# Rows of four heads' maxima on twelve partitions, sent through DRAM by three DMAs in place of eight, with maxima 88 tiles ahead in place of 80

### What is the reference?

```python
def _mha(q, k, v, wq, wk, wv, wo):          # one node of the cell, H = 8
    qh = (q @ wq).reshape(B, S, H, dh)
    kh = (k @ wk).reshape(B, S, H, dh)
    vh = (v @ wv).reshape(B, S, H, dh)
    scores = jnp.einsum('bqhd,bkhd->bhqk', qh, kh) / jnp.sqrt(dh)
    attn = jax.nn.softmax(scores, axis=-1)
    ctx = jnp.einsum('bhqk,bkhd->bqhd', attn, vh).reshape(B, S, d)
    return ctx @ wo

# rotary attention, 16 heads of 8
q, k = _rope(q, k)
attn = jax.nn.softmax(jnp.einsum('bhqd,bhkd->bhqk', q, k) * scale, axis=-1)
y = jnp.einsum('bhqk,bhkd->bhqd', attn, v)
```

### What was edited?

The three parts of the maxima of a group are stored so that a query tile's twelve rows (three parts of four heads) lie together, and one transposing matmul per query tile, four in all, takes the place of sixteen. The rows come out on partitions 0 to 11 in place of 0 to 2 of four strips. One DMA takes them to a buffer in DRAM, SyncE waits for it, and two DMAs bring them back into the two halves of `qst`, each for all four heads. The maxima run 88 tiles ahead in place of 80, and the rows job stands at step 23 of a group in place of 27.

```diff
--- before.py
+++ after.py
@@ -40,7 +40,8 @@
 HEADS = 4
 GROUP = 16 * HEADS
 STEPS = GROUP // 2
-LEAD = GROUP + 16
+LEAD = GROUP + 24
+ROWS_STEP = 23
 STACKS = 3
 M_ROW = 32
 M_ROWS = 3
@@ -130,7 +131,7 @@
             if first + i not in (0, ROT_GROUP):
                 self.jobs[i, 3] = ("fold", node, b)
             if not (self.last_of_kind and i == self.groups - 1):
-                self.jobs[i, 27] = ("rows", node, b)
+                self.jobs[i, ROWS_STEP] = ("rows", node, b)
         if kind == "nas":
             self.nas_jobs()
         else:
@@ -359,7 +360,7 @@
     neg_max = sb("neg_max", [P, 2, 16], F32)
     neg_rest = sb("neg_rest", [P, 2, 16], F32)
     zeros = sb("zeros", [P, 4], F32)
-    max_parts = sb("max_parts", [P, 2, 16, M_ROWS], BF16)
+    max_parts = sb("max_parts", [P, 2, M_ROWS * HEADS, QT], BF16)
     recip = sb("recip", [P, 16], F32)
 
     cos, sin = big[:, 2 * N:3 * N], big[:, 3 * N:4 * N]
@@ -397,6 +398,7 @@
 
 
     scratch = {x: nc.dram_tensor(f"parts_{x}", [2, P, N], F32, kind="Internal").ap() for x in "qk"}
+    rows_sent = nc.dram_tensor("rows_sent", [2, M_ROWS * HEADS, BLK], F32, kind="Internal").ap()
     nothing = nc.dram_tensor("nothing", [M_ROWS, BLK], F32, kind="Internal").ap()
 
     def rows_of(x, part, dim, heads, c0, c1):
@@ -416,7 +418,7 @@
         prep_full prep_free_0 prep_free_1 prep_free_2 prep_free_3 prep_parts_ready prep_sent_0 prep_sent_1
         prep_high_ready prep_sum_ready
         job_full job_read_act job_read_dve high_ready parts_ready parts_sent
-        heads_recip rot_sum_done max_rows_in
+        heads_recip rot_sum_done max_rows_out max_rows_in
         q_weights_in k_weights_in v_weights_in o_weights_in nas_k_in rot_k_in queries_in_0 queries_in_1
         low_cleared cell_turned cell_copied edges_ready gates_ready gates_copied low_turned low_copied hid_full hid_free
         mlp_full mlp_free pads_ready out_ready rot_swapped rot_high_ready out_in""".split()}
@@ -520,11 +522,12 @@
         def send_max_rows(group):
 
             sp.wait_ge(S["job_read_act"], ENDS[rows_jobs(group)][1])
-            for h in range(HEADS):
-                at = slot_at(group, h)
-                for row in (M_ROW, HALF + M_ROW):
-                    load(qst[row:row + M_ROWS, at:at + BLK].bitcast(F32), max_rows[STRIP * h:STRIP * h + M_ROWS, :],
-                         "max_rows_in")
+            load(rows_sent[group % 2], max_rows[0:M_ROWS * HEADS, :], "max_rows_out")
+            sp.wait_ge(S["max_rows_out"], 16 * (group + 1))
+            at = slot_at(group, 0)
+            for row in (M_ROW, HALF + M_ROW):
+                load(qst[row:row + M_ROWS, at:at + HEADS * BLK].bitcast(F32).rearrange("p (h n) -> p h n", n=BLK),
+                     rows_sent[group % 2].rearrange("(r h) n -> r h n", h=HEADS), "max_rows_in")
 
         def stage_keys(kind, node, at, source, semaphore=None):
 
@@ -634,7 +637,7 @@
                     wait_read(sp, jobs["k2"])
                     send_parts("k", SPLIT[jobs["k2"]])
                     stage_keys(kind, c + 1, b * KEYS, 0)
-                if (i, 27) in x.jobs:
+                if (i, ROWS_STEP) in x.jobs:
                     send_max_rows(g + 1)
 
             if kind == "nas" and x.last_of_kind:
@@ -659,17 +662,19 @@
         pool.memset(kst[0:M_ROWS, 0:BLK].bitcast(F32), 0.0).then_inc(S["nothing_made"], 1)
         pool.wait_ge(S["nothing_made"], 1)
 
-        def split_max(neg, out3, step_sem, done_sem, n, i):
-
+        def split_max(neg, out, step_sem, done_sem, n, i):
+
+            high, middle, low = (out[:, i, HEADS * r:HEADS * (r + 1), :].rearrange("p h t -> p (h t)")
+                                 for r in range(M_ROWS))
             none = zeros[:, 0:1].to_broadcast([P, 16])
-            pool.tensor_tensor(out3[:, i, :, 0], neg[:, i, :], none, ALU.add).then_inc(S[step_sem], 1)
+            pool.tensor_tensor(high, neg[:, i, :], none, ALU.add).then_inc(S[step_sem], 1)
             pool.wait_ge(S[step_sem], 3 * n + 1)
-            pool.tensor_tensor(neg_rest[:, i, :], neg[:, i, :], out3[:, i, :, 0], ALU.subtract).then_inc(S[step_sem], 1)
+            pool.tensor_tensor(neg_rest[:, i, :], neg[:, i, :], high, ALU.subtract).then_inc(S[step_sem], 1)
             pool.wait_ge(S[step_sem], 3 * n + 2)
-            pool.tensor_tensor(out3[:, i, :, 1], neg_rest[:, i, :], none, ALU.add) \
+            pool.tensor_tensor(middle, neg_rest[:, i, :], none, ALU.add) \
                 .then_inc(S[step_sem], 1)
             pool.wait_ge(S[step_sem], 3 * n + 3)
-            pool.tensor_tensor(out3[:, i, :, 2], neg_rest[:, i, :], out3[:, i, :, 1], ALU.subtract) \
+            pool.tensor_tensor(low, neg_rest[:, i, :], middle, ALU.subtract) \
                 .then_inc(S[done_sem], 1)
 
         def local_masks(t):
@@ -810,8 +815,8 @@
 
         def rows_copy(job, group):
             act.wait_ge(S["job_full"], job + 1)
-            need(act, S["max_rows_in"], 16 * 2 * HEADS * group)
-            act.activation(max_rows[0:P - STRIP + M_ROWS, :], job_bank(job)[0:P - STRIP + M_ROWS, :], ACT.Copy) \
+            need(act, S["max_rows_out"], 16 * group)
+            act.activation(max_rows[0:M_ROWS * HEADS, :], job_bank(job)[0:M_ROWS * HEADS, :], ACT.Copy) \
                 .then_inc(S["job_read_act"], 1)
 
         def turn_copy(job):
@@ -1108,9 +1113,8 @@
             pe.wait_ge(S["maxparts_ready"], g + 1)
             bank = start_job(job)
             for t in range(QT):
-                for h in range(HEADS):
-                    last = pe.matmul(bank[STRIP * h:STRIP * h + M_ROWS, t * P:(t + 1) * P],
-                                     max_parts[:, g % 2, QT * h + t, :], ident_b[:, :], start=True, stop=True)
+                last = pe.matmul(bank[0:M_ROWS * HEADS, t * P:(t + 1) * P], max_parts[:, g % 2, :, t], ident_b[:, :],
+                                 start=True, stop=True)
             last.then_inc(S["job_full"], 1)
 
         def max_tile(j):
@@ -1240,7 +1244,7 @@
                     ahead = n + LEAD
                     if s == 0:
 
-                        pe.wait_ge(S["max_rows_in"], 16 * 2 * HEADS * (g + 1))
+                        pe.wait_ge(S["max_rows_in"], 16 * 2 * (g + 1))
                     if ahead % GROUP == 0 and ahead < end_of(g):
                         to = ahead // GROUP
                         pe.wait_ge(queries_in[to % 2], queries_count(to))
```

### What does the profiler show before the change?

One profiled execution on the slowest core, in us unless ns is written; L12 is line 12 of the kernel. 1 busy time (PEld: TensorE's weight loads), 2 busy tenths in 40 slices (PEclk: granted clock), 3 DMA queues, 4 the chain that ended last, 5 costly groups with the idle time before them and its releaser, 6 DMA issues.

```text
span 3924.2 us, 53450 instructions
## 1 busy us (share of the span) xinstructions
PE 3432.2 (87%) x19888; PEld 1265.5 (32%) x19888; DVE 2846.3 (73%) x5080; ACT 2366.6 (60%) x4539; POOL 150.1 (4%) x402
## 2 busy tenths in 40 slices
PE   7959888898888888888888988889479999998996
PEld 4433333333333333333333333332233333333324
DVE  3258888788888888888888888883567676688814
ACT  2314777776667667777776766776216555567652
POOL 3400000000000000000000000000000000000000
PEclk7667999999999999999999999997656575689857
DMA  0042122112211111122222221110210000000000
GB/s 19 1 76 41 38 39 38 38 32 37 39 37 33 33 35 34 34 38 39 40 39 38 39 37 25 24 25 3 64 56 19 7 14 12 13 19 14 8 1 11
DMA packets 93593, 116.85 MB, mean 30 GB/s; under 512 B 18675, under 2 KB 52979, under 8 KB 93078
## 3 DMA queue, kind: packets, MB, share of 16 engines
q1 hardware_dynamic: 93334, 113.43, 14.7%
HBM read 79.82 MB, written 30.41 MB: 28 GB/s over the span
## 4 chain that ended last, share of the span: by engine, by line
PE 67%; ACT 13%; SPq 8%; DVE 6%; DMA 4%; issue 2%; POOL 0%; DVEq 0%; ACTq 0%
PE ps L1157 27%; PE ps L1141 24%; ACT big L906 11%; SPq L457 8%; PE ps L1090 4%; PE ps L1125 3%; DMA qst<-ob 3%; DVE row_max L1518 2%; PE ps L1003 2%; PE ps L1078 1%; ACT ob L814 1%; PE ps L991 1%; PE ps L1023 1%; PE ps L1095 1%; DVE parts L1569 1%
## 5 line engine op out<-in xcount | busy, mean ns | idle before, releaser
L1518 DVE TENSOR_REDUCE row_max<-ps 128x1 f32<-128x512 f32 x4096 | 2551.7, 682 | 587.0 <-PE ps L1125 551.8
L906 ACT ACTIVATE big<-ps 128x512 f32<-128x512 f32 x4096 | 2121.2, 602 | 877.8 <-PE ps L1141 873.4
L1141 PE MATMUL ps<-qst,kst 51*128 51x512 f32 (+1 forms) x4096 | 1639.2, 493 | 311.9 <-ACT big L906 203.0
L1125 PE MATMUL ps<-kst,qst 51*128 51x512 f32 (+1 forms) x4096 | 1652.0, 496 | 58.9 <-DMA kst<-parts_k 51.5
L1141 PEld LDWEIGHTS ps<-qst,kst 51*128 51x128 f32 (+1 forms) x4096 | 756.2, 207 | 1663.9 <-ACT big L906 1162.9
L1157 PE MATMUL ps<-big,vst 128*17 128x512 f32 x8192 | 1245.2, 684 | 1.4 <-ACT big L906 1.4
L1125 PEld LDWEIGHTS ps<-kst,qst 51*128 51x128 f32 (+1 forms) x4096 | 765.4, 207 | 169.6 <-DVE row_max L1518 43.0
L1157 PEld LDWEIGHTS ps<-big,vst 128*17 128x17 f32 x8192 | 139.7, 98 | 293.7 <-ACT big L906 180.2
L1537 DVE RECIPROCAL recip<-ps 128x16 f32<-128x16 f32 x64 | 16.5, 258 | 216.5 <-PE ps L1078 216.5
L665 POOL TENSOR_TENSOR max_parts<-neg_max,zeros 128x16 bf16<-128x16 f32 x64 | 14.4, 225 | 3267.0 <-DVE neg_max L1523 3144.5
L814 ACT ACTIVATE ob<-ps 99x512 f32<-99x512 f32 x64 | 38.3, 599 | 165.9 <-PE ps L1112 165.9
(11 more groups left out here) (177 smaller groups left out, 1224.6 us busy)
## 6 DMA issues: line engine op xcount, KB each, us to landing
qst<-parts_q SPq DMA_DIRECT2D x288, 128.0 KB
kst<-parts_k SPq DMA_DIRECT2D x176, 128.0 KB, 4.7
parts_q<-parts SPq DMA_DIRECT2D x28, 512.0 KB, 2.8
parts_k<-parts SPq DMA_DIRECT2D x20, 512.0 KB, 2.8
qst<-ob SPq DMA_DIRECT2D x512, 6.0 KB
qst<-parts_q SPq DMA_DIRECT2D x128, 64.0 KB
parts_k<-big SPq DMA_DIRECT2D x8, 512.0 KB, 7.1
qst<-nothing SPq DMA_DIRECT2D x128, 24.0 KB
```

The costliest lines, as they stand in the source:

```text
L906: act.activation(probs[:, n % 8, :], ps[:, n % SCORE_BANKS, :], ACT.Exp, scale=float(dims[kind]) ** -0.5).then_inc(S["exp_done"], 1)
L1125: pe.matmul(turn_bank(TURN_OF[j]), qst[rows_at, q0:q0 + P], kst[rows_at, k0:k0 + BLK], start=True, stop=True).then_inc(S["tile_ready"], 1)
L1141: pe.matmul(ps[:, n % SCORE_BANKS, :], kst[rows_at, k0:k0 + P], qst[rows_at, q0:q0 + BLK], start=True, stop=True).then_inc(S["st_ready"], 1)
L1518: dve.tensor_reduce(row_max[:, g % 2, to:to + 1], turn_bank(TURN_OF[j]), AX.X, ALU.max) \
```

### How long did it take before?

| what | value |
|---|---|
| time, median of 3 runs | 3923.23 us (3920.0 to 3943.98) |
| the profiled execution: its own time, its span | 3926.02 us, 3924.2 us |
| mean granted TensorE clock of the span | 0.843 |
| granted clock of 2950 to 3100, 3100 to 3300 and 3300 to 3500 us (rotary part) | 0.65, 0.62, 0.68 |
| busy TensorE / VectorE / ScalarE / GpSimd | 3432.2 / 2846.3 / 2366.6 / 150.1 us |
| TensorE, 1024 transposing matmuls of the rows jobs (128x3 by 128x128) | 27.9 us, 231 ns each |
| ScalarE, 64 copies of the rows (99x512) | 38.3 us, 599 ns each |
| VectorE, 4096 maxima of 128x512 | 2551.7 us, 682 ns each |
| DMA `qst<-ob` (the rows of maxima), issues | 512 of 6 KB |
| DMA `parts_q<-parts` (a write to DRAM), issue to landing | 2.8 us |
| chain that ended last: TensorE / ScalarE / SyncE's queue / DMA | 67% / 13% / 8% / 4% |

### What was expected?

TensorE was taken to set the pace in the attention groups, waiting for the rows of maxima at each group's start. 3923 - 109 (wait) - 125 (clock) - 20 (transposes) + 10 (maxima) = 3680 us, 8 in 10 between 3580 and 3800.

### What happened to the run time?

The kernel now needs 8.5% less time.

The changed kernel takes 3624.49 us, median of four executions (3576.27 to 3647.84), against 3921.61 us for the kernel before, median of four measured beside it (3900.39 to 3943.98): 297 us less. The ratio is 0.9155, 95% interval 0.9048 to 0.9261, which makes it 331 us faster. It compares only executions within 1.5% of a kernel's fastest, and so leaves out the profiled execution (3644.61 us) and the slowest (3647.84 us), whose mean TensorE clocks were 0.905 and 0.903 against 0.928 in the fastest.

What follows compares the result with a forecast made beforehand.

Steps and rivals of the forecast that it cites:

- The wait is covered: At each attention group's start, TensorE's wait for the rows of maxima, 108.6 us in 61 groups, goes: minus 109 us.
- The earlier start covers it, the new path is not shorter: Rows job: starting four steps earlier gains at least 5.4 us, over the longest wait of 3.3; new path 6.1 to 7.7 against 6.7.
- The clock: Node and rotary parts: TensorE's clock falls after such waits; 60% of 210 us is counted as gained, 125 us.
- slow stretches: Times at a low clock, costing a fifth: 110 us in the rotary part, some 50 in the 800 us before, as much earlier.
- Four transposing matmuls for sixteen: In the rows job on TensorE, four transposing matmuls in place of sixteen give about 20 us.
- Eight more maxima ahead of each loop: Ahead of two loops, eight more maxima on VectorE, 0.69 us each, cost 10 us.
- The strongest way to the other side: Clock stays at 0.50 through the rotary part, losing the 109 us and 60 more: 3980 us; chance of slower 0.03.

### Why was the prediction right, and where it was off?

The forecast was 3680 us (3580 to 3800), faster by over 1% with a chance of 0.92; it took 3624.49 us, and the gain was 297 us in place of 243 (3923 less 3680).

The main cause of the gain: TensorE no longer stands idle, 1.8 us on average, before the first score of a group. The rows of maxima came 108.6 us late in 61 groups before, and do not come late at all now. This takes out the wait itself, 109 us, and it keeps TensorE's clock from falling behind each wait, which is worth more than the wait: 281.4 us between the two profiled spans, less 108.6, is 173 us. Runs from both sides bear this out. With eight useless matmuls run in the wait, the kernel before took 3720.34 us instead of 3948.97 (medians, the same chip), though its rows came no sooner; its profiled span was 195 us shorter. With a wait of 1.87 us put back at each group's start, the changed kernel took 3924.93 us at best, as much as before the change; its profiled span grew by 280.4 us, 165 more than the waits put back. So the clock is worth 165 to 195 us in the profiled executions; as executions of the changed kernel differ by 72 us among themselves, this size is a rough one.

- **The wait is covered: minus 109 us.** Right. It went from 108.6 us to none. The job that starts four steps earlier was to gain 5.4 us or more; in the traces, the rows of a group have 10.9 us in place of 5.0.
- **The earlier start covers it, the new path is not shorter.** The first half was right: with only the four steps' earlier start, and the eight old DMAs, the kernel took 3612.12 us without a wait for them. The second half failed. The estimate of 6.1 to 7.7 us took the 2.8 us landing of a 512 KB write for the 24 KB write to DRAM, and 0.68 us an issue. In the trace after, SyncE waits 81.9 us in 64 times for that write, 1.3 us each, and the issues take 0.31 us out and 0.56 us for both back:

```profile
SPq L459 <- DMA rows_sent<-ob: 81.9, 64, 2.7
```

  With the new path alone, at the old step and with the old 5.0 us of room, the kernel took 3592.88 us and waited 1.5 us in all. So either half of the change would have brought the gain, and neither can be called the one that did.
- **The clock: 125 us, 60% of the 210 us that the slow stretches were reckoned to cost.** The mechanism was right and this term of the sum too small: it came to 165 to 195 us. By part, the 173 us are some 53 in the node part (137.9 us shorter, of which 84.7 were the wait), where the forecast had put the whole cost of the slow stretches at 100, and some 122 in the rotary part (145.4 us shorter, of which 23.9 were the wait), where it had put it at 110. So the share of 60% held in the node part and failed in the rotary part. In the forecast the reason for 60% was that the clock was low where a stage began; it still is, but for some 160 us of busy work at the rotary start in the profiled execution, and from there on it is 1.00 for 500 us. The rows that the forecast cited for the fall show it beside a rise: in the kernel before the clock was 0.50 from 3212 to 3340 us, 1.00 from 3342 to 3346, and 0.50 again from 3348, behind a wait of 1.4 us. The Trainium skill, "TensorE: Matmul & The Clock Gate", in "What's actually happening", says that the default state is throttled and that activity releases the throttle. By that rule useless matmuls in a wait keep the clock up, and the trace agrees: 0.96 without them and 1.00 with them from 400 to 1000 us.
- **Four transposing matmuls for sixteen: minus 20 us.** This failed; it came to about 1 us. The sixteen took 0.41 us in all and the four take 0.39 us, with 219 ns for each one; from the start of the value matmuls ahead of the job to the first score behind it passed 1.21 us before (1539.22 to 1540.43) and 1.19 after (1422.45 to 1423.64). The sixteen wrote to four strips of partitions and overlapped. The Trainium skill says in the same page, under "Packing small matmuls — row/col tiling", that small matmuls placed on separate tiles of the array run concurrently; 16 of 219 ns in 0.41 us agree with it.
- **Eight more maxima ahead of each loop: plus 10 us.** Not to be seen apart. The kernels with 88 and with 80 tiles ahead and no wait to speak of spread over 3597 to 3624 us and 3581 to 3621 us.

That the sum came within 56 us of the measured time is in part luck: the 20 us counted for the transposing matmuls did not come, but stood in the sum for a part of what the clock's term lacked.

The strongest way to the other side, that the clock stays at 0.50 through the whole rotary part, did not come: from 2900 to 3400 us it was 1.00.

### What carries over to other kernels?

A wait of under 2 us that comes back in a loop on TensorE is to be priced by the matmuls behind it as well: here the slow stretches that followed cost 165 to 195 us where the waits cost 109. To tell whether the clock hangs on idling, fill the wait with useless matmuls; if the kernel becomes faster with more work, as it did here, idling was at least a part of it, and having the data there earlier saves the wait on top. Before giving a transfer a new path to shorten it, see how much earlier it can start: a few steps of lead did as much here as rebuilding the path.

### What did the runs show of the hardware?

Once the clock had fallen, a TensorE that was busy all the time did not always bring it back soon. Two stretches of the changed kernel's profiled execution (start:end, length, then busy us and count of TensorE, its weight loads, VectorE, ScalarE and GpSimd, the granted clock, DMA share, GB/s):

```profile
2740.00:2890.00 150.00, 149.94 (x492) 55.53 (x491) 109.22 (x181) 57.05 (x108) 4.30 (x10) 0.50 0.06 13
2900.00:3200.00 300.00, 274.59 (x1844) 98.05 (x1842) 280.21 (x467) 235.42 (x459) 7.80 (x26) 1.00 0.09 18
```

TensorE was busy for 149.94 of 150 us, at 0.50, with no wait, and the clock came back only then. After the wait shown in the node part it came back far sooner: in the kernel before, TensorE began again at 1547.88 us, and the clock was 0.57 from 1548 to 1550, 0.58 from 1550 to 1552 and 1.00 from 1552. The Trainium skill's rule that activity releases the throttle, cited above, is thus not the whole story in the rotary part, and the measurement decides; no run here tells why.

How long this stretch lasts differs between the profiled executions. At the rotary start TensorE was busy for all of 150 us at 0.50 in the changed kernel, for 109.94 of 110 us (2740 to 2850) with the earlier start alone, and for 69.25 of 70 us (2730 to 2800) with the new path alone; their profiled spans were 3642.8, 3622.0 and 3583.1 us. The end of the node part differed as well: from 2570 to 2600 us the clock was 0.50 in the changed kernel and 1.00 with the new path alone. Executions of one kernel likewise went by their mean clock, from 3576.27 us at 0.928 to 3647.84 us at 0.903 for the changed kernel; where it was low in those that have no trace is not shown. The kernel with the wait put back spread most, from 3924.93 us (0.849) to 4246.09 us (0.676).

Also not expected: a round trip through DRAM in three issues (2.08 us to the end of the last issue) beat eight direct transfers of 6 KB from SBUF to SBUF, which kept SyncE's queue for 5.47 us. An issue of those cost 0.64 us (median), of the others 0.26 and 0.31 us.
